# Keys in four transfers and values in one per batch, with the later batches' loads issued behind more weight loads

### Which function is being tuned?

```python
def _L0_xattn_ref(q, k, v, start_pos, mask):
    scores = jnp.einsum('bsgrd,btgd->bgrst', xq, xk) / math.sqrt(HEAD_DIM)
    scores = scores + mask
    probs = jax.nn.softmax(scores.astype(jnp.float32), axis=-1)
    out = jnp.einsum('bgrst,btgd->bsgrd', probs, xv)

def _L0_ffn_ref(x, w1, w1_scale, w3, w3_scale, w2, w2_scale):
    g = linear_dsv3(xf, w1, w1_scale)
    u = linear_dsv3(xf, w3, w3_scale)
    h = jax.nn.silu(g) * u
    y = linear_dsv3(h, w2, w2_scale)

x = x + _L0_xattn_ref(_layernorm(x, axis=-1), ctx_1024, ctx_1024, 0, mask_SxS2_ff0)
x = x + _L0_ffn_ref(_layernorm(x, axis=-1), ...)
```

### Which lines change?

Of each batch, the eight key transfers (16 rows each) become four (32 rows each), with the source described by four dimensions, and the four value transfers become one over all 128 rows. Rows and bytes stay the same. The order of SyncE's loads is changed too: `x`, keys and values of batches 2 and 3 stood between the weight loads 2 to 5; now `x` of batches 2 and 3 follows weight loads 5 and 9, and their keys and values follow loads 7 and 11.

```diff
--- before.py
+++ after.py
@@ -233,6 +233,17 @@
         def tokens(b, j):
             return slice(b * S + j * TILE, b * S + (j + 1) * TILE)
 
+        line = GROUPS * HALVES * P
+
+        def key_rows(b, r):
+
+            at = kd.offset + b * P * line + r * (16 * line + 32)
+            return bass.AP(kd.tensor, at, [[64 * line, 2], [line, 16], [P, GROUPS * HALVES], [1, 32]])
+
+        def value_rows(b):
+
+            return bass.AP(vd.tensor, vd.offset + b * P * line, [[P, 4], [line, 32], [4 * P, OCTS], [1, 32]])
+
         block = ctx.enter_context(nc.Block())
 
         @block.sync
@@ -243,18 +254,11 @@
                     sp.dma_start(xs[:, :, tokens(b, j)], xr[b, :, :, j * TILE:(j + 1) * TILE]).then_inc(in_x[2 * b + j], 16)
 
             def load_keys(b):
-                pairs = kd[b].rearrange("(w r d) x (q t) -> w r d x q t", w=2, r=4, q=4)
                 for r in range(4):
-                    for w in range(2):
-                        row = 32 * r + 16 * w
-                        sp.dma_start(kt[row:row + 16, b, :, :], pairs[w, r, :, :, r, :]).then_inc(in_k[b], 16)
+                    sp.dma_start(kt[32 * r:32 * r + 32, b, :, :], key_rows(b, r)).then_inc(in_k[b], 16)
 
             def load_values(b):
-                groups = vd[b].rearrange("p (o w h) c -> p o w h c", w=2, h=2)
-                for w in range(2):
-                    for half in range(HALVES):
-                        row = 64 * w + 32 * half
-                        sp.dma_start(vp[row:row + 32, b, :, :], groups[0:32, :, w, half, 0:32]).then_inc(in_v[b], 16)
+                sp.dma_start(vp[:, b, :, :], value_rows(b)).then_inc(in_v[b], 16)
 
             def load_weights(k):
                 for kind in range(3):
@@ -280,17 +284,13 @@
             load_x(1)
             load_keys(1)
             load_values(1)
-            load_weights(2)
-            load_x(2)
-            load_weights(3)
-            load_keys(2)
-            load_values(2)
-            load_weights(4)
-            load_x(3)
-            load_keys(3)
-            load_values(3)
-            for k in range(5, len(LOADS)):
+            for k in range(2, len(LOADS)):
                 load_weights(k)
+                if k in (5, 9):
+                    load_x((k + 3) // 4)
+                if k in (7, 11):
+                    load_keys((k + 1) // 4)
+                    load_values((k + 1) // 4)
                 if k >= CHUNKS and (k - CHUNKS) % LATER == RAW - 1:
                     store((k - CHUNKS) // LATER)
             store(B - 1)
@@ -392,7 +392,7 @@
                 b, o = divmod(q, OCTS)
                 if o == 0:
                     pe.wait_ge(xn_done, 2 * (b + 1))
-                    pe.wait_ge(in_k[b], 16 * 8)
+                    pe.wait_ge(in_k[b], 16 * 4)
                 for r in range(4):
                     if r == 3:
 
@@ -415,7 +415,7 @@
             def values(q):
                 b, o = divmod(q, OCTS)
                 if o == 0:
-                    pe.wait_ge(in_v[b], 16 * 4)
+                    pe.wait_ge(in_v[b], 16)
 
                 pe.wait_ge(e_done, q + 1 if b > 0 else q // 2 * 2 + 2)
                 dst = o_bank(q)
@@ -501,7 +501,7 @@
             token_masks(0, [s_ps[:, r, :] for r in range(4)])
             back(0, 0, 0)
             token_masks(1, [f_ps[:, r, :] for r in range(2)])
-            pe.wait_ge(in_k[0], 16 * 8)
+            pe.wait_ge(in_k[0], 16 * 4)
             token_scores(0)
             back(0, 0, 1)
             pe.wait_ge(xn_done, 2)
@@ -765,11 +765,8 @@
 
             act.wait_ge(in_ident, 16)
             act.activation(ident[:, :], sel_raw[:, HALVES, :], ACT.Copy, scale=-1.0).then_inc(ident_done, 1)
-            pairs = kd[0].rearrange("(w r d) x (q t) -> w r d x q t", w=2, r=4, q=4)
             for r in range(4):
-                for w in range(2):
-                    row = 32 * r + 16 * w
-                    act.dma_start(kt[row:row + 16, 0, :, :], pairs[w, r, :, :, r, :]).then_inc(in_k[0], 16)
+                act.dma_start(kt[32 * r:32 * r + 32, 0, :, :], key_rows(0, r)).then_inc(in_k[0], 16)
             act.wait_ge(in_mask, 16)
             act.activation(mask_split[:, :], mask_raw[:, :], ACT.Copy).then_inc(const_act, 1)
             act.wait_ge(in_sel, 16)
```

### What does the profiler show before the change?

One profiled execution on the slowest core, in us unless ns is written; L12 is line 12 of the kernel. 1 busy time (PEld: TensorE's weight loads), 2 busy tenths in 40 slices (PEclk: granted clock), 3 DMA queues, 4 the chain that ended last, 5 costly groups with the idle time before them and its releaser, 6 DMA issues.

```text
span 345.6 us, 7410 instructions
## 1 busy us (share of the span) xinstructions
PE 324.3 (94%) x2767; PEld 294.9 (85%) x2767; DVE 183.2 (53%) x403; ACT 188.7 (55%) x526; POOL 182.2 (53%) x230
## 2 busy tenths in 40 slices
PE   7898688389999989999999999999999999999996
PEld 3666388379989989998999999899899999999995
DVE  2547666166785954557556635566664513333332
ACT  2358276489979822444756432374575413666640
POOL 5242857376877881235644840326536812466650
PEclk9999899969999999999999999999999999999999
DMA  6842135642554340103222230222321401232101
GB/s 180 232 119 83 37 89 156 192 109 80 137 150 109 93 132 22 63 30 84 71 65 61 62 93 0 66 54 65 94 64 30 123 31 63 63 91 93 33 1 61
DMA packets 30547, 29.20 MB, mean 84 GB/s; under 512 B 12720, under 2 KB 19376, under 8 KB 30512
## 3 DMA queue, kind: packets, MB, share of 16 engines
q1 hardware_dynamic: 28336, 28.47, 29.3%
q10 hardware_dynamic: 2176, 0.26, 0.5%
HBM read 26.63 MB, written 2.10 MB: 83 GB/s over the span
## 4 chain that ended last, share of the span: by engine, by line
PE 85%; DVE 3%; SPq 3%; POOL 2%; ACT 2%; issue 2%; DMA 1%; ACTq 1%; POOLq 0%; DVEq 0%
PE f_ps L456 16%; PE f_ps L458 15%; PE f_ps L457 15%; PE f_ps L474 8%; PE f_ps L475 7%; PE f_ps L476 7%; PE s_ps L423 2%; PE s_ps L402 2%; PE s_ps L425 2%; SPq L250 2%; PE s_ps L400 2%; PE s_ps L411 2%; PE s_ps L325 1%; ACTq L772 1%; PE s_ps L316 1%
## 5 line engine op out<-in xcount | busy, mean ns | idle before, releaser
L850 POOL TENSOR_TENSOR w_lo<-w_raw,w_hi 128x512 fp32r<-128x512 f32 x87 | 111.5, 1292 | 51.0 <-DVE w_hi L641 35.7
L456 PE MATMUL f_ps<-xn_hi,w_hi 128*128 128x256 f32 x448 | 129.9, 290 | 1.8 <-issue 1.4
L458 PE MATMUL f_ps<-xn_lo,w_hi 128*128 128x256 f32 x448 | 126.6, 282 | 0.0
L457 PE MATMUL f_ps<-xn_hi,w_lo 128*128 128x256 f32 x448 | 126.4, 282 | 0.0
L731 ACT ACTIVATE w_raw<-w_raw,scl 128x128 f32<-128x128 f32 x348 | 107.7, 390 | 7.7 <-DMA w_raw<-w_dram 7.7
L456 PEld LDWEIGHTS f_ps<-xn_hi,w_hi 128*128 128x128 f32 x448 | 85.4, 191 | 10.4 <-issue 9.8
L457 PEld LDWEIGHTS f_ps<-xn_hi,w_lo 128*128 128x128 f32 x448 | 85.5, 191 | 0.0
L458 PEld LDWEIGHTS f_ps<-xn_lo,w_hi 128*128 128x128 f32 x448 | 85.3, 190 | 0.0
L863 POOL TENSOR_TENSOR h_lo<-h,h_hi 128x256 fp32r<-128x256 f32 x56 | 41.4, 740 | 73.5 <-ACT h_hi L764 59.5
L618 DVE SCALAR_TENSOR_TENSOR tg<-th,f_ps 128x256 f32<-128x256 f32 x56 | 23.5, 420 | 84.3 <-ACT th L755 84.2
L474 PE MATMUL f_ps<-h_hi,w_hi 128*128 128x256 f32 x224 | 64.1, 286 | 0.0
(11 more groups left out here) (115 smaller groups left out, 302.4 us busy)
## 6 DMA issues: line engine op xcount, KB each, us to landing
w_raw<-w_dram SPq DMA_DIRECT2D x87, 256.0 KB, 2.7
xs<-xr_dram SPq DMA_DIRECT2D x8, 256.0 KB, 4.3
out_dram<-xs SPq DMA_DIRECT2D x8, 256.0 KB, 2.3
kt<-kd_dram SPq DMA_DIRECT2D x24, 32.0 KB, 2.7
kt<-kd_dram ACTq DMA_DIRECT2D x8, 32.0 KB, 4.6
vp<-vd_dram SPq DMA_DIRECT2D x16, 16.0 KB, 2.1
e<-mask_dram SPq DMA_DIRECT2D x1, 128.0 KB, 3.8
e<-sel_dram SPq DMA_DIRECT2D x1, 128.0 KB, 3.6
```

The lines of the kernel that those rows point to most:

```text
L456: pe.matmul(dst, w_hi[:, ring, kind, o, :], xn_hi[:, b % 2, o, :], start=(o == 0), stop=False)
L457: pe.matmul(dst, w_lo[:, ring, kind, o, :], xn_hi[:, b % 2, o, :], start=False, stop=False)
L458: last = pe.matmul(dst, w_hi[:, ring, kind, o, :], xn_lo[:, b % 2, o, :], start=False, stop=(o == OCTS - 1))
L850: pool.tensor_tensor(w_lo[:, slot, kind, :, :], w_raw[:, kind, k % RAW, :, :], w_hi[:, slot, kind, :, :].bitcast(F32), ALU.subtract).then_ ...
```

### How long did it take before?

| what | value |
|---|---|
| median of 3 runs | 347.25 us |
| the profiled execution's own time | 347.44 us |
| its span | 345.6 us |
| PE busy | 324.3 us (94%) |
| ACT busy | 188.7 us (55%) |
| POOL busy | 182.2 us (53%) |
| key transfers, SyncE | 24 of 32 KB |
| key transfers, ScalarE | 8 of 32 KB |
| value transfers, SyncE | 16 of 16 KB |
| weight transfers, SyncE | 87 of 256 KB |

### What did the forecast say?

TensorE was taken to bound the steps, apart from one stall around 65 us. From 347.25 us, 8 us for the stall and 0.6 us for the prologue were subtracted, giving 338.6 us, range 336.0 to 342.5 us.

### What happened to the run time?

Run time went up by 5.7%.

The changed kernel takes 367.1 us (median of 4 runs, 366.79 to 367.38) against 347.41 us before (median of 4), a ratio of 1.057 (95% interval 1.055 to 1.060). It is slower by about 20 us, where 338.6 us was forecast. The profiled spans are 365.2 and 345.6 us.

The account below looks back on a forecast made before the run.

Parts of the forecast that it names:

- the merged transfers should cost about one issue each: Key and value transfers: no bytes are added and issue cost seems not to grow with pieces, so about one issue each.
- A merged transfer badly spread over the engines: Strongest way to end slower: batch 0's keys on a single DMA engine, about 17 us late, some 355 us.
- all ways to end slower: Chance 0.04 in all for a slower kernel, against 0.93 for faster and 0.03 for the same.
- the 13 ns a piece: Prologue, bad-spread case: time per 128-byte piece, 0.5% x 16 x 345.6 us / 2176.
- those 26 us: Prologue, bad-spread case: time for batch 0's 2048 key pieces on a single engine, at 13 ns each.
- the stall's end: Steps around 65 us: weight loads 4 and 5 go ahead of batches 2 and 3, so TensorE's 5.78 us wait goes.
- ScalarE gives the mask up about 2.7 us sooner: Prologue: four key issues take half of eight's 5.32 us; VectorE's mask half starts up to 0.68 us sooner, gaining about 0.6.
- the 7.65 us wait of ScalarE: Steps around 65 us: ScalarE waits for weight load 5 behind batch 3's key and value issues; ending it gains about 8 us.
- The 9.6 us: 20 us around the stall: TensorE idle 6.22 us plus about 3.4 us of low clock; about 8 us taken as gain.
- the low clock: 20 us around the stall: mean granted clock of 0.83 costs about 3.4 us and should go with the wait.
- The sum of 338.6 us: Whole kernel: 347.25 us less 8 us in the steps and 0.6 us in the prologue.

### Why was the prediction wrong?

The main cause of the measured outcome: each merged key transfer ran on only 2 of the 16 DMA engines, because its source is described as 2 blocks of 256 pieces of 128 bytes. In the trace the data of such a transfer ends with 2 increments of its semaphore, where each small key transfer of the kernel before has 16. Where only keys moved they came at 27 GB/s, ScalarE's four issues took 18.21 us instead of 5.32 us, and the first gate matmul started 17.5 us later (59.58 against 42.09 us). In kernels whose key rows were laid next to one another, but for one unused row behind each block, 2 blocks gave 364.3 us, 4 blocks 346.8 us and 16 blocks 337.6 us, with the same pieces, bytes and transfers.

The Trainium skill, page "DMA: Bandwidth & Descriptors", section "Why a DMA increments its semaphore by 16 and not by 1", states that a DMA runs on the largest number of engines, at most 16, that divides the slowest dimension other than 1 on both sides, as the instruction carries it. The runs agree: 27 GB/s with 2 blocks, 55 GB/s with 4, near 9.5 ns a piece and engine in both. The data of a key transfer ends with 2 increments of its semaphore with 2 blocks and with 4 with 4 blocks; with 16 blocks a transfer has 16.

Point by point:

- *"No bytes are added, and an issue's cost seems not to grow with its pieces, so the merged transfers should cost about one issue each."* This is the step that failed: the prologue, forecast to gain 0.6 us, lost 17.5 us. It took the cost from issues that ran on well spread transfers. With the keys' rows evenly spaced, the same 512 pieces do cost one issue (four issues in 2.71 us, where eight small ones took 5.32 us). As the change describes them, in 2 blocks, the later batches' key issues have a median of 2.39 us, the 2.4 us that 65.5 KB take at 27 GB/s: the queue stopped taking new transfers until old ones had drained.
- *A merged transfer badly spread over the engines makes the keys some 17 us late, for about 355 us.* This was named as the way to end slower, and the bad spread is what happened, but all ways to end slower were given 0.04. The diff held the evidence: an outermost dimension of 2 where every key and value transfer of the kernel before had 16 or more rows at one stride. Two things went otherwise than described. TensorE stood still first for the mask, which the issues held back, and then for 2.17 us for the keys. And that the keys came about as late as forecast is luck. One engine would land them at 2.63 + 26 = 28.6 us, 15.7 us after their first use at 12.90 us (not 17), and they were first used at 28.06 us. But the 13 ns a piece behind those 26 us is how long a piece is in flight; the pace was 9.4 ns on each of two engines, which is 9.6 us for the 2048 pieces. They took longer since batch 1's keys ran beside them: from 18 to 24 us ScalarE's queue moved only 589 of the 1278 packets. The 355 us also took the stall's end for granted.
- *ScalarE gives the mask up about 2.7 us sooner, of which 0.6 us passes on.* The order of work was read rightly, and that is why the loss was so large: the mask stands behind the issues, so it came 12.9 us later (20.92 against 8.00 us). With the transfers spread, ScalarE's mask half came at 6.69 us, 1.3 us sooner and not 2.7, because it then waited for the mask's own data. TensorE's first mask matmul started 0.63 us sooner in one profile of that program (8.59 against 9.22 us), as forecast, and 1.17 us sooner in another (8.05 us), where these matmuls were also shorter (1.16 for 2.04 us); the gate matmuls started at 41.30 and 39.64 us, 0.8 and 2.4 us sooner than before.
- *Moving the loads behind more weight loads ends the 7.65 us wait of ScalarE and gives about 8 us.* The mechanism was right, and the size too large for the order by itself. The order alone gave 3.7 us by the medians (343.1 against 346.8 us) and 6.3 us in the steps of the one execution profiled, the fastest. There 5.25 + 2.53 us of small key and value issues still stood ahead of a later weight load and cost ScalarE waits of 2.71 and 3.03 us; the rest of the difference stays open. In the changed kernel the slow transfers took 8.21 + 2.42 us at that place, and the wait came back at 7.43 us. The steps took the least time only with transfers that are few and well spread: 295.9 us against 303.5 us before. That 7.6 us comes near the 8 us forecast. The 9.6 us that these were taken from counted some time twice: of 3.4 us put down to the low clock, 5 x 0.21 = 1.05 us lay between 65 and 70 us, where TensorE stood still anyway; from 70 to 75 us the clock of 0.53 cost 4.96 x 0.47 = 2.3 us.
- *The sum of 338.6 us.* That is near what the change gives once its transfers are spread: 337.9 us with the host's rows evenly spaced, and 337.4 to 338.0 us in three repeats of that program. For the change as it was made, the sum lacks the cost of the spread.

### What carries over to other kernels?

Before merging transfers, read the outermost dimension of both sides as the built instruction carries it: neighbouring dimensions that touch are joined, others are not, and a 2 or a 4 left outermost confines the transfer to that many engines. A slow transfer shows first as long issues on its queue (2.39 us where 0.6 is usual) and a flat low rate, and it holds up whatever the same engine or queue does next, here the mask and the weights. Changing where loads stand can only move a stall. Here it went when the block of issues that was moved also became shorter: ahead of the same weight load 8, issues of 8.21 + 2.42 us cost ScalarE a wait of 7.43 us, 5.25 + 2.53 us (small transfers) one of 2.71 us, 5.09 + 1.14 us (keys in 4 blocks) one of 1.02 us, and 3.71 + 0.63 us (rows evenly spaced) none.

### What did the runs show that was not expected?

The same pieces, bytes and transfers span 27 us of kernel time (364.3 to 337.6 us) by the number of blocks in their description alone. Four blocks are already enough for the steps: with them the steps take 345.6 - 50.11 = 295.5 us and with sixteen 335.3 - 39.65 = 295.7 us (ScalarE's longest wait for a weight is 1.02 us with four, and TensorE loses nothing by it). So the whole difference between them, 9.2 us by the medians, lies in the prologue, where weights and `x` load at the same time. Merging the issues shortened more than the queue: with key and value issues of 2.62 + 0.63 us ahead of weight load 12, in place of 5.91 + 2.54 us, no wait of ScalarE for a weight was left in the steps.
